# Routing from the turned sum: one turn of the rows instead of two in the stage between a convolution and a mixture of experts

**Trace summary.** One profiled execution on the slowest core, in us unless ns is written; L12 is line 12 of the kernel. 1 busy time (PEld: TensorE's weight loads), 2 busy tenths in 40 slices (PEclk: granted clock), 3 DMA queues, 4 the chain that ended last, 5 costly groups with the idle time before them and its releaser, 6 DMA issues. The chain is left out here.

```text
span 2687.5 us, 45895 instructions
## 1 busy us (share of the span) xinstructions
PE 2161.9 (80%) x14922; PEld 1729.6 (64%) x14923; DVE 1740.7 (65%) x3667; ACT 704.3 (26%) x2167; POOL 1176.9 (44%) x1579
## 2 busy tenths in 40 slices
PE   7999986778699999788988048888578998848776
PEld 5777755777589899678988035666367777633332
DVE  4666666996686766544443558777556666738997
ACT  3333321221321111211211013333233333323332
POOL 2434345991355555443440625555334444413333
PEclk9999987995799999899999568978789999979998
DMA  4113135651543333343421641010121011031111
GB/s 142 71 63 125 55 110 145 133 124 59 171 133 112 109 105 100 128 139 115 143 98 70 201 130 32 24 47 24 62 96 48 32 39 39 24 130 36 47 47 40
DMA packets 117087, 238.38 MB, mean 89 GB/s; under 512 B 12704, under 2 KB 33824, under 8 KB 114944
## 3 DMA queue, kind: packets, MB, share of 16 engines
q1 hardware_dynamic: 97920, 180.56, 20.2%
q0 software_dynamic: 9856, 39.85, 4.7%
q10 hardware_dynamic: 9216, 16.78, 3.0%
HBM read 160.97 MB, written 76.19 MB: 88 GB/s over the span
## 5 line engine op out<-in xcount | busy, mean ns | idle before, releaser
L92 PE MATMUL moes_gu_ps<-moes_xT_hi,moes_wu_hi 128*128 128x256 f32 x704 | 203.9, 290 | 6.4 <-DVE moes_wd_lo L1688 6.4
L93 PE MATMUL moes_gu_ps<-moes_xT_lo,moes_wu_hi 128*128 128x256 f32 x704 | 203.6, 289 | 0.0
L94 PE MATMUL moes_gu_ps<-moes_xT_hi,moes_wu_lo 128*128 128x256 f32 x704 | 203.4, 289 | 0.0
L412 POOL TENSOR_SCALAR mha_p_sb<-mha_p_sb,mha_rsum 128x128 f32<-128x128 f32 (+1 forms) x256 | 104.0, 425 | 223.7 <-DVE mha_rsum L774 223.6
L412 POOL TENSOR_SCALAR cross_p_sb<-cross_p_sb,cross_rsum 128x256 f32<-128x256 f32 x256 | 117.7, 478 | 173.8 <-DVE cross_rsum L774 173.7
L412 POOL TENSOR_SCALAR gqa_p_sb<-gqa_p_sb,gqa_rsum 128x128 f32<-128x128 f32 (+1 forms) x256 | 113.3, 442 | 145.5 <-DVE gqa_rsum L774 130.4
L668 ACT ACTIVATE cross_p_sb<-cross_s_ps,cross_nmax 128x256 f32<-128x256 f32 x256 | 117.8, 473 | 213.5 <-DVE cross_nmax L768 213.3
L92 PE MATMUL moee_gu_ps<-moee_xT_hi,moee_w_hi 128*128 128x256 f32 x504 | 147.8, 293 | 27.6 <-issue 27.6
L668 ACT ACTIVATE mha_p_sb<-mha_s_ps,mha_nmax 128x128 f32<-128x128 f32 (+1 forms) x256 | 104.2, 420 | 207.2 <-DVE mha_nmax L765 207.2
L668 ACT ACTIVATE gqa_p_sb<-gqa_s_ps,gqa_nmax 128x128 f32<-128x128 f32 (+1 forms) x256 | 104.2, 420 | 186.7 <-DVE gqa_nmax L765 186.7
L2239 PE MATMUL mxf_gu_ps<-mx_wT,mxf_xqT 128*128 128x512 bf16 x512 | 129.8, 400 | 24.6 <-DVE mxf_inner L2414 23.4
(11 more groups left out here) (470 smaller groups left out, 7097.9 us busy)
## 6 DMA issues: line engine op xcount, KB each, us to landing
moee_wraw<-in_moe_experts POOLq DMA_DIRECT2D x24, 768.0 KB, 4.9
sorted_x<-mha_zeros SPq DMA_DIRECT2D x16, 1024.0 KB, 7.9
moes_mx_w<-in_mx_weights SPq DMA_DIRECT2D x48, 256.0 KB, 2.8
moee_x_sb<-sorted_x SPq DMA_DIRECT2D x22, 512.0 KB, 3.8
sorted_y<-moee_o_sb SPq DMA_DIRECT2D x21, 512.0 KB, 3.0
moes_stage<-in_moe_shared SPq DMA_DIRECT2D x11, 768.0 KB, 4.2
convb_strip_hi<-strips ACTq DMA_DIRECT2D x32, 256.0 KB, 3.6
convb_strip_lo<-strips ACTq DMA_DIRECT2D x32, 256.0 KB, 4.2
```

Source lines behind the costliest of these rows:

```text
L92: nc.tensor.matmul(out, lhs[0], rhs[0], start=first, stop=False)
L93: nc.tensor.matmul(out, lhs[0], rhs[1], start=False, stop=False)
L94: return nc.tensor.matmul(out, lhs[1], rhs[0], start=False, stop=last)
L412: last = nc.gpsimd.tensor_scalar(p, p, rsum[:, u % 2, a, tt:tt + 1], out_scale, ALU.mult, ALU.mult)
```

**Timings so far.**

- time, median of 3 (lowest to highest): 2689.32 us (2682.59 to 2700.85)
- time of the profiled execution: 2689.17 us
- its span: 2687.5 us
- busy PE, PEld, DVE, ACT, POOL: 80%, 64%, 65%, 26%, 44%
- TensorE clock granted, mean of the span: 0.897

**Computes.**

```python
x = _layernorm(x + _L0_xattn_ref(ctx_2048, ctx_2048, x, L0_xattn_ssm_kernel, L0_xattn_D, 8), axis=-1)
# at the head of _L0_ffn_ref, x as 2048 rows of 512:
logits = x @ router_weight.T                      # 8 experts
probs = jax.nn.softmax(logits.astype(jnp.float32), axis=-1)
top_v, top_i = jax.lax.top_k(probs, TOP_K)        # 2 of 8
...
out = out + jax.nn.sigmoid(x @ shared_gate_w.T) * shared   # a ninth column
```

**Patch.** Rows of x and of the convolution are added while both are turned, on GpSimd, into a new ring `rT` of four tiles. TensorE turns that sum back once, and LayerNorm's statistics and its normalisation read it from PSUM. The router is no longer multiplied by the normalised rows but by `rT` itself: from each column of the router its mean over the 512 channels is subtracted once (4 small matmuls and one subtraction), and the logits are multiplied by `rstd` at the end. So `turn`, ScalarE's copy of it and VectorE's `add` are gone.

```diff
+                def add(n):
+                    if n >= R:
+                        pool.wait_ge(scored, n - R + 1)
+                    half = slice(n % NT * (CH // NT), (n % NT + 1) * (CH // NT))
+                    x = qT[:, :, half, 0:CW, n // NT]
+                    o = oT[:, :, n // NT, half, :]
+                    nc.gpsimd.tensor_tensor(rT[:, n % R].rearrange("p k (h i) -> p k h i", i=CW), o, x, ALU.add).then_inc(added, 1)
+                nc.gpsimd.memset(mean_of[:, :], 1.0 / D).then_inc(consts, 1)
+                for n in range(R):
+                    add(n)
...
                 for n in range(N):
                     pool.wait_ge(var_ready, n + 1)
-                    nc.gpsimd.tensor_tensor(rstd[:, n % R, :], veps[:, n % R, :], c.half[:, 0:1], ALU.pow).then_inc(rstd_ready, 1)
+                    nc.gpsimd.tensor_tensor(rstd[:, n:n + 1], veps[:, n:n + 1], c.half[:, 0:1], ALU.pow).then_inc(rstd_ready, 1)
+                    if n + R < N:
+                        add(n + R)
...
-                for n in range(N):
-                    act.wait_ge(turned, n + 1)
-                    if n >= 2:
-                        act.wait_ge(scored, n - 1)
-                    nc.scalar.activation(xT[:, n % 2].rearrange("p k t -> p (k t)"), t_ps[:, n % 2, :], ACT.Copy).then_inc(copied, 1)
...
+                pe.wait_ge(router_in, 16)
+                pe.wait_ge(consts, 1)
+                for k in range(KC):
+                    last = nc.tensor.matmul(m_ps[:, 0:E + 1], mean_of[:, :], router[:, k, :], start=k == 0, stop=k == KC - 1)
+                last.then_inc(averaged, 1)
                 def back(n):
-                    if n >= 2:
-                        pe.wait_ge(summed, n - 1)
+                    pe.wait_ge(added, n + 1)
+                    if n >= R:
+                        pe.wait_ge(y_ready, n - R + 1)
                     for k in range(LC):
-                        src = oT[:, k, n // NT, n % NT * (CH // NT):(n % NT + 1) * (CH // NT), :].rearrange("p h i -> p (h i)")
-                        last = nc.tensor.transpose(o_ps[:, n % 2, k * P:(k + 1) * P], src, c.ident[:, :])
+                        last = nc.tensor.transpose(r_ps[:, n % R, k * P:(k + 1) * P], rT[:, n % R, k, :], c.ident[:, :])
                     last.then_inc(turned_back, 1)
-                def turn(n):
-                    pe.wait_ge(y_ready, n + 1)
-                    if n >= 2:
-                        pe.wait_ge(copied, n - 1)
-                    for k in range(KC):
-                        last = nc.tensor.transpose(t_ps[:, n % 2, k * P:(k + 1) * P], y_sb[:, n % R, k * P:(k + 1) * P], c.ident[:, :])
-                    last.then_inc(turned, 1)
                 def score(n):
-                    pe.wait_ge(copied, n + 1)
                     for k in range(KC):
-                        last = nc.tensor.matmul(l_ps[:, n, :], xT[:, n % 2, k, :], router[:, k, :], start=k == 0, stop=k == KC - 1)
+                        last = nc.tensor.matmul(l_ps[:, n, :], rT[:, n % R, k, :], centred[:, k, :], start=k == 0, stop=k == KC - 1)
                     last.then_inc(scored, 1)
                 back(0)
-                back(1)
-                pe.wait_ge(router_in, 16)
+                pe.wait_ge(centred_ready, 1)
                 for n in range(N):
-                    if n + 2 < N:
-                        back(n + 2)
-                    if n:
-                        score(n - 1)
-                    turn(n)
-                score(N - 1)
+                    if n + 1 < N:
+                        back(n + 1)
+                    score(n)
...
+                average = m_ps[:, 0:E + 1].rearrange("p (o e) -> p o e", o=1).to_broadcast([P, KC, E + 1])
+                nc.vector.tensor_tensor(centred[:, :, :], router[:, :, :], average, ALU.subtract).then_inc(centred_ready, 1)
...
-                    nc.vector.tensor_tensor(r_sb[:, n % R, :], o_ps[:, n % 2, :], x_sb[:, n, :], ALU.add).then_inc(summed, 1)
...
-                    nc.vector.bn_stats(stats[:, n % R, :], r_sb[:, n % R, :]).then_inc(stat, 1)
+                    nc.vector.bn_stats(stats[:, n % R, :], r_ps[:, n % R, :]).then_inc(stat, 1)
...
-                        dve.wait_ge(turned, n - R + 1)
-                    nc.vector.tensor_scalar(y_sb[:, n % R, :], r_sb[:, n % R, :], mv[:, n % R, 0:1], rstd[:, n % R, :],
+                    nc.vector.tensor_scalar(y_sb[:, n % R, :], r_ps[:, n % R, :], mv[:, n, 0:1], rstd[:, n:n + 1],
                                             ALU.subtract, ALU.mult).then_inc(y_ready, 1)
...
-                step(nc.vector.tensor_copy(logits[:, :, :], l_ps[:, :, :]))
+                step(nc.vector.tensor_tensor(logits[:, :, :], l_ps[:, :, :],
+                                             rstd[:, :].rearrange("p (n o) -> p n o", o=1).to_broadcast([P, TILES, E + 1]), ALU.mult))
```

More of the change, by code:

```diff
@@ L1098, in convolution @@
             assert N == TILES
-            R = 3
-            r_sb = sb("r_sb", [P, R, D], F32)
+            R = 4
+            rT = sb("rT", [P, R, LC, P], F32)
             y_sb = sb("y_sb", [P, R, D], F32)
             stats = sb("stats", [P, R, 6], F32)
[L1103 to L1106, removed]
+            mv = sb("mv", [P, TILES, 2], F32)
+            veps = sb("veps", [P, TILES], F32)
+            rstd = sb("rstd", [P, TILES], F32)
+            mean_of = sb("mean_of", [P, P], F32)
             router = sb("router", [P, KC, E + 1], F32)
+            centred = sb("centred", [P, KC, E + 1], F32)
             logits = sb("logits", [P, TILES, E + 1], F32)
@@ L1122, in convolution @@
             first = sb("first", [P, E], F32)
-            o_ps = ps("o_ps", [P, 2, D], F32)
-            t_ps = ps("t_ps", [P, 2, D], F32)
+            r_ps = ps("r_ps", [P, R, D], F32)
             l_ps = ps("l_ps", [P, TILES, E + 1], F32)
-            r_ps = ps("r_ps", [P, 512], F32)
+            rank_ps = ps("rank_ps", [P, 512], F32)
             n_ps = ps("n_ps", [P, 512], F32)
+            m_ps = ps("m_ps", [P, 512], F32)
             router_in, consts = sem("router_in"), sem("consts")
             y_stored = [sem(f"y_stored{u}") for u in range(R)]
-            turned_back, summed, stat, mean_ready = sem("turned_back"), sem("summed"), sem("stat"), sem("mean_ready")
+            added, turned_back, stat, mean_ready = sem("added"), sem("turned_back"), sem("stat"), sem("mean_ready")
             var_ready, rstd_ready, y_ready = sem("var_ready"), sem("rstd_ready"), sem("y_ready")
-            turned, copied, scored = sem("turned"), sem("copied"), sem("scored")
+            averaged, centred_ready, scored = sem("averaged"), sem("centred_ready"), sem("scored")
             own, taken_ready, ranked, gapped, squashed = (sem("own"), sem("taken_ready"), sem("ranked"), sem("gapped"),
@@ L1151, in _ @@
                                allow_small_or_imprecise_dtypes=True).then_inc(consts, 1)
-                pool.wait_ge(consts, 3)
+                pool.wait_ge(consts, 4)
                 nc.gpsimd.affine_select(out=before[:, :], in_=before[:, :], compare_op=ALU.is_gt, fill=0.0, base=0,
@@ L1174, in back, with score @@
                     for k in range(LC):
-                        src = oT[:, k, n // NT, n % NT * (CH // NT):(n % NT + 1) * (CH // NT), :].rearrange("p h i -> p (h i)")
-                        last = nc.tensor.transpose(o_ps[:, n % 2, k * P:(k + 1) * P], src, c.ident[:, :])
+                        last = nc.tensor.transpose(r_ps[:, n % R, k * P:(k + 1) * P], rT[:, n % R, k, :], c.ident[:, :])
                     last.then_inc(turned_back, 1)
-                def turn(n):
-                    pe.wait_ge(y_ready, n + 1)
-                    if n >= 2:
-                        pe.wait_ge(copied, n - 1)
+                def score(n):
@@ L1183, in turn @@
                     for k in range(KC):
-                        last = nc.tensor.transpose(t_ps[:, n % 2, k * P:(k + 1) * P], y_sb[:, n % R, k * P:(k + 1) * P], c.ident[:, :])
-                    last.then_inc(turned, 1)
-                def score(n):
-                    pe.wait_ge(copied, n + 1)
-                    for k in range(KC):
-                        last = nc.tensor.matmul(l_ps[:, n, :], xT[:, n % 2, k, :], router[:, k, :], start=k == 0, stop=k == KC - 1)
+                        last = nc.tensor.matmul(l_ps[:, n, :], rT[:, n % R, k, :], centred[:, k, :], start=k == 0, stop=k == KC - 1)
@@ L1191, in score @@
                     last.then_inc(scored, 1)
                 back(0)
-                back(1)
-                pe.wait_ge(router_in, 16)
+                pe.wait_ge(centred_ready, 1)
                 for n in range(N):
-                    if n + 2 < N:
-                        back(n + 2)
-                    if n:
-                        score(n - 1)
-                    turn(n)
-                score(N - 1)
-                pe.wait_ge(consts, 4)
+                    if n + 1 < N:
+                        back(n + 1)
+                    score(n)
@@ L1205, in _ @@
```

(41 more changed lines are left out.)

**Effect.** Faster: a run takes 0.9% less time than it did.

The changed kernel takes 2664.64 us (median of 14 runs, 2655.90 to 2677.86) against 2690.14 us before (14 runs beside them, 2682.59 to 2700.85). The ratio is 0.991, with a 95% interval of 0.9895 to 0.9926. The profiled execution has a span of 2661.5 us, 26.0 us less than before.

A forecast was written before the change was run, and what follows sets the result against it. TensorE was taken to bound the stage: 16 tiles of 2.65 us, 42.4 us, after about 1.9 plus 1.9 us of start, put routing at 667.0 instead of 682.2, 15 us less: 2674 us, range 2664 to 2684.

The forecast's parts named there:

- What bounds the stage: Changed stage of 72 us: TensorE bounds it, weight loads 18.6 us of 20, VectorE 10.2, GpSimd 3.0, clock 0.50.
- The pace after the change: TensorE's time per tile in the changed stage: 0.87 turn back plus 1.78 score, 2.65 us; 16 tiles 42.4 us.
- the same sum: TensorE's weight loads per tile before the change: 0.87 turn back, 1.78 score, 0.90 second turn, together 3.55 us.
- The start: Before the first turn back: about 1.9 us until the router lands, about 1.9 for averaging matmuls; first turn near 624.4.
- The averaging matmuls: Added on TensorE at the stage's start, with the shape of one score: about 1.9 us.
- A clock of 1.00: TensorE's clock in this stage: would give up to some 20 us more; faster by over 1% had chance 0.12.
- The fear: GpSimd's strided add at three times its row: 4.37 us a tile, kernel near 2703 us; slower by over 1%: 0.04.

**Why the prediction came out right, and what in it was off.**

The prediction was 2674 us, 15 us less than before, with a range of 2664 to 2684; 2664.64 us was measured, 25.5 less and only 0.6 us inside the range. The chance of a change within 1% was given as 0.84, and the median fell by 0.95%. The mechanism was right. The size has two parts: the stage gave 18.4 us where 15 were forecast, and 7 us more came from outside the stage, where the prediction expected nothing; that they didn't carry the time out of the range is luck. "The stage" is here the time from the issue of the router's transfer to the instruction that reads the logits, and "the pace" the time from one tile's turn back to the next one's.

- **What bounds the stage.** The prediction said that TensorE does, at a granted clock of 0.50, with VectorE and GpSimd well below it. That was right. The main cause of the gain is that the second turn of the rows left TensorE: the pace fell from 3.51 to 2.46 us a tile and the stage from 61.5 to 43.1 us. With the work of that turn put back, as idle transposes, into the changed kernel, 13.6 of the 18.4 us that the stage had lost came back (43.1 to 56.7 us) and the kernel took 2686.0 us (ratio to the kernel before 0.9979, 0.9959 to 0.9999), although VectorE's add and ScalarE's copy stayed out. The opposite part alone, the sum on GpSimd and LayerNorm from PSUM with the turn kept, left the pace at 3.51 us a tile and made the stage 1.5 us longer (63.0 us).
- **The pace after the change.** The prediction added the durations of the weight loads of a turn and a score, 0.87 + 1.78 us, to 2.65 us a tile. It was 2.46. This is the mis-sized term: 16 x 0.19 = 3.1 us. A load's duration in these rows runs past the start of the next group's first load: in the changed kernel the score's eight start at 651.01 us and last 1.83 us, to 652.84, yet the next turn's loads start at 652.58. Starts give 0.89 us for a turn and 1.57 for a score. In the Trainium skill, "Perfetto Trace Analysis", section "Identifying the Most-Contended Engine", the weight loads' busy share is named, beside the share of peak arithmetic, as the measure of TensorE to prefer over the busy share of the matmuls. This trace agrees for the question of what bounds the stage (20.00 of 20 us after the change), not for a sum of terms.
- **Why the same sum had fitted before.** 0.87 + 1.78 + 0.90 = 3.55 us came close to the real 3.51, but only because two errors met. The overlap made it too long by about a quarter of a microsecond, and it left out a wait of 0.21 us for ScalarE's copy in each tile. That wait was printed in the row that the prediction drew the score's 1.78 us from, as 0.23 us behind ScalarE, and was passed over. With the score moved one tile later, a third buffer for the copy and the same work, the old kernel's pace fell to 3.30 us and its stage by 4.1 us. The change took that wait out along with the turn, since the router's input no longer passes through PSUM and ScalarE. So of the 18.4 us about 13.5 are the second turn's work (16 x 0.84, from 3.30 to 2.46 us a tile), about 3.4 (16 x 0.21) are the wait behind ScalarE, and the remaining 1.5 is put down to the start and the end, which no run took apart.
- **The start.** It was put at 3.8 us to the first turn back; it was 3.4 (618.93 to 622.28 us). The averaging matmuls were put at 1.9 us and took 1.5 by their starts, the same overlap once more.
- **The clock.** A clock of 1.00 was set aside because nothing in the new mix of work would be denser. The clock did stay at 0.50, but the premise was wrong: the weight loads went from 18.59 to 20.00 us of 20, so the stage did get denser.
- **GpSimd.** Its add was put at 1.28 us by the nearest row, from another stage, and took 1.52. The fear was a time three times that row, because x is read with a stride; it came to 1.2 times, and 1.52 + 0.55 = 2.07 us stays under 2.46. The Trainium skill, "GPSIMD Engine Reference", section "Performance pitfalls for Q7 kernels", puts reads at steps of over 8 bytes at about 50% more per element. Here one of two inputs steps 32 bytes and the add is 19% longer; the two rows differ in more than the stride, so the direction agrees and the size isn't tested.
- **The remainder.** The medians differ by 25.5 us, the stage by 18.4. The prediction had said that the later stages keep their lengths. Run again, the changed kernel came 19.7 us under its companion (ratio 0.9936, 0.9914 to 0.9957), and the kernel before, compared with itself, came out at 0.9983 (0.9965 to 1.0002). The unchanged parts took 2618.4 us in the changed kernel's first trace and 2624.4 in its second, 2626.0 and 2628.8 before. Over all executions the changed kernel took 2667.8 us on average (20 of them) and the kernel before 2689.5 (59), 21.7 us less with a standard error of 1.7. Executions of one kernel differ with the granted clock: the kernel before took 2693.5 us on average where its mean clock was 0.895 or less and 2681.7 where it was 0.900 or more. At an equal clock outside the stage the change comes to about 19 us, an estimate from a straight line through 45 executions of the kernel before. So the 7 us go with a slightly higher clock in the rest. Whether that is chance alone, or the change has a part in it of a few microseconds, is open.

**What to carry to other kernels.**

Size a stage that TensorE bounds from the starts of TensorE's instructions, not from the sum of their durations, and subtract the small waits printed in brackets before adding up work: a wait of 0.2 us in each of 16 tiles was a fifth of what this change gave in its stage. Where TensorE sets the pace, a linear step put behind a normalisation (here the router) can read the raw turned rows, with the mean folded into its weights and the scale applied at the end; that saves a turn and a copy. Moving work from VectorE to GpSimd gave this stage nothing by itself (63.0 us instead of 61.5). Before a few tenths of a per cent are explained, compare the kernel with itself, and look at the mean granted clock of each execution.

**What the runs showed of the hardware.**

- TensorE's clock stayed at 0.50 (1.2 GHz) through the whole stage, before and after, though PE was busy for 20.00 of 20 us and, after, its weight loads as well. Before this stage, under the convolution's 288-column matmuls, it was 1.00 (560 to 600 us). It fell while TensorE was idle between the two stages: in the kernel before, where the last of these matmuls started at 613.03 us and the first transpose at 620.68, it was 1.00 from 612 to 614 us, 0.84 from 614 to 616 and 0.50 from 616 on. It came back under the next stage's 256-column matmuls: 0.50 from 704 to 708 us, where each takes 0.41 us, and 1.00 from 712 to 716, where each takes 0.28. What the stage issues is transposes and matmuls of 9 columns. The Trainium skill, "TensorE: Matmul & The Clock Gate", section "Part 4: PE-mode transpose", says that the clock doesn't rise for transposes, which don't count as activity in the same way. The traces agree as far as they go; no run here separates the transposes from the 9-column matmuls.
- Normalising 128x512 on VectorE takes 0.80 us with the input in PSUM and took 0.52 with it in SBUF; the statistics take 0.70 and took 0.68. The Trainium skill, "VectorE: DVE Perf Modes", section "Why PSUM operands drop a tier", says that a PSUM operand rules out the mode that reads one tensor through both ports; the two durations of the normalising agree with it in direction. It cost nothing here, off the path.
- Eight weight loads of float32 with 9 columns behind them take 1.57 us by the starts and four transposes 0.89 us, about 0.2 us for each load in either, all at a granted clock of 0.50.

The groups of the two VectorE instructions in the kernel before (mean ns behind the busy us), to set beside the 803 and 699 ns after:

```profile
L1226 DVE BATCH_NORM_STATS2 convc_stats<-convc_r_sb 128x6 f32<-128x512 f32 x16 | 10.9, 683 | 0.0
L1241 DVE TENSOR_SCALAR convc_y_sb<-convc_r_sb,convc_mv,convc_rstd 128x512 f32<-128x512 f32 x16 | 8.3, 518 | 0.7 <-POOL convc_rstd L1157 0.7
```
